# Ternary weights: rounding on GpSimd, then one sign pass on ScalarE in place of two clamping passes on GpSimd

## What was changed

GpSimd keeps the first pass, `raw * wrec + MAGIC`, which rounds. Its two clamping passes are gone. ScalarE applies its sign function to `raw - MAGIC`, one pass per quarter, after steps 4 and 6 of the units in which GpSimd rounds. ScalarE's absolute-value pass, which came after steps 3 and 6 of earlier units, now comes after steps 4 and 6. A clearing of the padding of the last weight moves to the next unit, and a constant -MAGIC is added.

```diff
+        magic_neg = sb("magic_neg", [P, 1], F32)
...
+        def act_ternary(act, w, q):
+
+            if w == 0 and q == 0:
+                act.wait_ge(magic_set, 2)
+            act.wait_ge(w_round[w], q + 1)
+            nc.scalar.activation(ternq(w, q), raw(w, q), ACT.Sign, bias=magic_neg[:]).then_inc(w_tern[w], 1)
+
...
-                if r in (3, 6):
+                if r in (4, 6):
                     for w in range(3):
                         if at - WEIGHT_SUMS[w] in (0, 1):
                             act_abs(act, w, 2 * (at - WEIGHT_SUMS[w]) + r // 6)
+                        if at - WEIGHT_ROUNDS[w] in (0, 1):
+                            act_ternary(act, w, 2 * (at - WEIGHT_ROUNDS[w]) + r // 6)
...
-        def pool_ternary(pool, w, q):
+        def pool_round(pool, w, q):
 
             if q == 0:
                 own_wait(pool, w_fac, w + 1)
             own_wait(pool, w_abs, 4 * w + 4)
             nc.gpsimd.tensor_scalar(raw(w, q), raw(w, q), wrec[:, w:w + 1], MAGIC, ALU.mult, ALU.add).then_inc(w_round[w], 1)
-            own_wait(pool, w_round[w], q + 1)
-            nc.gpsimd.tensor_scalar(ternq(w, q), raw(w, q), MAGIC, 1.0, ALU.subtract, ALU.min).then_inc(w_min[w], 1)
-            own_wait(pool, w_min[w], q + 1)
-            nc.gpsimd.tensor_scalar(ternq(w, q), ternq(w, q), -1.0, 1.0, ALU.max, ALU.mult).then_inc(w_tern[w], 1)
...
-                            pool_ternary(pool, w, q)
-                if at == WEIGHT_ROUNDS[1] + 1:
+                            pool_round(pool, w, q)
+                if at == WEIGHT_ROUNDS[1] + 2:
                     own_wait(pool, w_tern[1], 4)
+                    own_wait(pool, vg_ready, 2 * (at // 4) + 2)
                     nc.gpsimd.memset(XV[ILAST:P, 3, 2 * DQ - HID:2 * DQ], 0.0).then_inc(down_zero, 1)
...
+            g.memset(magic_neg[:], -MAGIC).then_inc(magic_set, 1)
```

More of the change, by code:

```diff
@@ L205, in build @@
         w_abs, w_tot, w_psum, w_fac, w_step = sem("w_abs"), sem("w_tot"), sem("w_psum"), sem("w_fac"), sem("w_step")
-        w_round, w_min, w_tern = ([sem(f"{name}{w}") for w in range(3)] for name in ("w_round", "w_min", "w_tern"))
+        w_round, w_tern = ([sem(f"{name}{w}") for w in range(3)] for name in ("w_round", "w_tern"))
         s_psum3 = sem("s_psum3")
@@ L777, in _ @@
                 act.wait_ge(w_tern[w], 4)
-            act.wait_ge(magic_set, 1)
             act_xq_copy(act, 0)
```

## The program it belongs to

```python
def bitlinear(x, w, scale):
    w_mean = jnp.mean(jnp.abs(w))
    w_q = jnp.clip(jnp.round(w / (w_mean + EPS)), -1.0, 1.0)
    w_eff = w_q * w_mean * scale
    return jnp.einsum('...i,oi->...o', x, w_eff)
...
x = x + _L0_attn_ref(_layernorm(x, axis=-1), L0_attn_w_q, ...)
# FFN of the layer norm of x:
xq = int4_quant(x)
gate = bitlinear(xq, w_gate, s_gate)
up = bitlinear(xq, w_up, s_up)
gate = jnp.square(jax.nn.relu(gate))
inter = int8_quant(up * gate)
return bitlinear(inter, w_down, s_down)
```

## The kernel as it stood

| what | value |
|---|---|
| time, median of three runs | 1050.96 us (1050.78 to 1052.41) |
| the profiled execution | 1049.26 us, its span 1046.9 us, granted TensorE clock 0.983 |
| TensorE busy | 956.8 us, 91% of the span |
| VectorE busy | 839.2 us, 80% |
| ScalarE busy | 764.9 us, 73% |
| GpSimd busy | 274.3 us, 26% |
| GpSimd L1152, multiply and round, one quarter | 1.41 us, x12 |
| GpSimd L1154, subtract and minimum, one quarter | 4.85 us (4.95 for the down weight), x12 |
| GpSimd L1156, maximum, one quarter | 4.85 us (4.95 for the down weight), x12 |
| chain that ended last | PE 60%, POOL 10%, ACT 9%, DVE 9%, issue 8% |

### Its profile

One profiled execution on the slowest core, in us unless ns is written; L12 is line 12 of the kernel. 1 busy time (PEld: TensorE's weight loads), 2 busy tenths in 40 slices (PEclk: granted clock), 3 DMA queues, 4 the chain that ended last, 5 costly groups with the idle time before them and its releaser, 6 DMA issues.

```text
span 1046.9 us, 16532 instructions
## 1 busy us (share of the span) xinstructions
PE 956.8 (91%) x5790; PEld 276.6 (26%) x5806; DVE 839.2 (80%) x1516; ACT 764.9 (73%) x1396; POOL 274.3 (26%) x321
## 2 busy tenths in 40 slices
PE   4799999999999999999989998899888998999997
PEld 3343222222222222222112221122111223444443
DVE  6597898888988888889878887789996245877774
ACT  5332788888888888898868887698886666776665
POOL 3500011101011010102991049601792220101110
PEclk9899999999999999999999999999999999999998
DMA  7300111121021123202122211141432002511000
GB/s 282 104 19 1 31 36 46 39 60 36 22 51 40 46 53 94 92 22 52 37 90 85 59 54 52 56 109 37 136 97 91 11 11 96 147 61 41 21 30 32
DMA packets 38040, 64.90 MB, mean 62 GB/s; under 512 B 3654, under 2 KB 19014, under 8 KB 37702
## 3 DMA queue, kind: packets, MB, share of 16 engines
q1 hardware_dynamic: 37958, 63.85, 20.8%
HBM read 42.27 MB, written 21.23 MB: 61 GB/s over the span
## 4 chain that ended last, share of the span: by engine, by line
PE 60%; POOL 10%; ACT 9%; DVE 9%; issue 8%; DMA 1%; SPq 1%; POOLq 0%; ACTq 0%; DVEq 0%
PE ps L429 16%; PE ps L373 12%; PE ps L351 7%; PE ps L408 7%; DVE mx L896 7%; PE ps L480 6%; PE ps L316 4%; PE ps L528 3%; PE ps L504 3%; POOL td L1154 2%; POOL tg L1154 2%; ACT PB L656 2%; POOL XV L1152 1%; ACT PB L738 1%; ACT nmT L667 1%
## 5 line engine op out<-in xcount | busy, mean ns | idle before, releaser
L896 DVE TENSOR_REDUCE mx<-ps 128x1 f32<-128x512 f32 x1024 | 643.7, 683 | 105.9 <-PE ps L373 105.6
L656 ACT ACTIVATE PB<-ps 128x512 f32<-128x512 f32 x1024 | 559.1, 596 | 135.9 <-PE ps L408 129.3
L373 PE MATMUL ps<-QK 48*128 48x512 f16 x1024 | 291.5, 387 | 31.5 <-DVE mx L896 25.8
L408 PE MATMUL ps<-QK 50*128 50x512 f16 x1024 | 291.6, 384 | 1.1 <-ACT XV L614 0.3
L429 PE MATMUL ps<-PB,Vg 128*32 128x512 f32 x2048 | 275.6, 611 | 0.0
L373 PEld LDWEIGHTS ps<-QK 48*128 48x128 f16 x1024 | 75.1, 93 | 370.1 <-DVE mx L896 296.3
L1129 POOL TENSOR_SCALAR nmb<-nm 128x16 f16<-128x16 f32 x32 | 6.5, 204 | 479.2 <-DVE nm L901 478.9
L351 PE MATMUL ps<-XV,wqk 128*128 128x512 f16 x384 | 112.2, 390 | 12.7 <-ACT nmT L667 12.0
L429 PEld LDWEIGHTS ps<-PB,Vg 128*32 128x32 f32 x2048 | 40.5, 108 | 109.0 <-ACT PB L656 78.8
L408 PEld LDWEIGHTS ps<-QK 50*128 50x128 f16 x1024 | 59.4, 94 | 34.9 <-ACT PB L656 20.2
L480 PE MATMUL ps<-wo,XV 128*128 128x512 f32 x128 | 61.0, 609 | 0.0
(11 more groups left out here) (128 smaller groups left out, 778.0 us busy)
## 6 DMA issues: line engine op xcount, KB each, us to landing
parts_d<-spl SPq DMA_DIRECT2D x64, 128.0 KB
att_d<-OS SPq DMA_DIRECT2D x32, 256.0 KB
QK<-parts_d SPq DMA_DIRECT2D x48, 128.0 KB, 4.7
QK<-parts_d SPq DMA_DIRECT2D x16, 256.0 KB, 4.6
XV<-att_d SPq DMA_DIRECT2D x2, 2048.0 KB, 9.9
QK<-rden_d SPq DMA_DIRECT2D x8, 512.0 KB, 6.8
wqk<-x SPq DMA_DIRECT2D x16, 256.0 KB, 3.8
out<-PB SPq DMA_DIRECT2D x16, 256.0 KB, 2.0
```

The lines of the kernel that those rows point to most:

```text
L373: nc.tensor.matmul(ps[:, at % S_BANKS, :], QK[rows, sup % 2, 2 * set_ + p, 0, half * HALF + qt * P:half * HALF + (qt + 1) * P], QK[rows, s ...
L408: nc.tensor.matmul(ps[:, T_BANK + n % T_BANKS, :], QK[rows, sup % 2, 2 * set_ + p, 1, kt * P:(kt + 1) * P], QK[rows, sup % 2, 2 * set_ + p ...
L656: nc.scalar.activation(PB[:, at % 3, 2 * (i % 2) + i // 2, :], ps[:, T_BANK + n % T_BANKS, :], ACT.Exp, scale=exp_reg).then_inc(probs, 1)
L896: nc.vector.tensor_reduce(mx[:, v % 2, idx, kh:kh + 1], ps[:, at % S_BANKS, :], AX.X, ALU.max).then_inc(s_used, 1)
```

## Timing with the edit

The kernel now needs 1.6% less time.

The changed kernel takes 1035.62 us (median of four, 1032.06 to 1036.2) against 1051.68 us before (median of four, 1050.78 to 1053.43). The ratio is 0.9838, with a 95% interval of 0.9812 to 0.9865. The profiled execution took 1035.73 us, its span 1034.0 us, at a granted TensorE clock of 0.992. GpSimd's busy time fell from 274.3 to 157.0 us, ScalarE's rose from 764.9 to 776.2 us, and TensorE's stays within 0.5 us (956.8 and 956.3 us).

The account below looks back on a forecast made before the run. TensorE paces attention, but GpSimd paces it where the change acts. Stalls and clock losses going (-18.6 us) plus twelve sign passes (+3.6 us) gave -15 us: 1036 us, range 1030 to 1043.

Parts of the forecast that it names:

- Why GpSimd falls behind: In two units per weight, GpSimd's 22 us of ternary work precedes the next split of row maxima; a unit lasts about 21.6 us.
- The stalls: In attention, TensorE's waits for the transposed maxima, 5.4, 5.2 and 3.0 us for the three weights, 13.6 us together, should go.
- The clock behind the stalls: In attention, TensorE's lower granted clock after three long stalls, estimated to lose about 5 us, should go too.
- The sign passes: In attention, twelve ScalarE passes over a quarter delay the exponentials by 0.3 us each, +3.6 us in all.
- The absolute-value pass one step later: In attention, moving ScalarE's absolute-value pass by one step costs nothing.
- The slower case: On ScalarE, each sign pass brings two table reloads of some 1.4 us, 34 us more, about 1069 us; slower 0.06.

## Review

### Why the prediction was right: late row maxima, not GpSimd's load

**Main cause.** In the kernel before, GpSimd worked on two quarters of a ternary weight before it split the next row maxima into their two half-precision parts. From one such split to the next it needed 26.3 us (494.32 to 520.64 us), in a unit that lasts 22.57 us where nothing is late. So the splits came late, and TensorE, whose program has the transpose of the split maxima ahead of the work behind it, stood still five times. That cost 19.0 us. The number comes from a kernel in which all three GpSimd passes stayed and only their order was changed, so that the splits came first: its attention, from a product ahead of the first ternary pass to one behind the last, was 19.0 us shorter (311.15 against 330.12 us), with GpSimd busy for 274.3 us in both executions, and it took 1030.2 us against 1052.2 us for the kernel before in the same runs. The change removes the same lateness by removing the passes, and pays 4.0 us for ScalarE's sign passes. The traces so give 15.0 us for the change in attention; the medians give 1051.68 - 1035.62 = 16.1 us.

**Why GpSimd falls behind.** The prediction set 22 us of ternary work against a unit of 8 key steps of 2.70 us, 21.6 us. Both sizes were off. The unit lasts 22.57 us. The two quarters took 23.0 us with the short pauses between passes (497.69 to 520.66 us), which alone would be late by 0.4 us. The other 3.4 us, the split itself and other small work ahead of the passes, were not in the prediction's account, and they make most of the 3.8 us by which GpSimd fell behind in this unit. That GpSimd falls behind was right, but the prediction's own figures put it only 0.4 us behind in a unit, too little for stalls of up to 4.4 us.

**The stalls.** The prediction took 13.6 us for TensorE's waits for the split maxima and said that all would go. In the changed kernel's trace none is left.

**The clock behind the stalls.** The prediction added about 5 us for lower granted clock, from one stretch at 0.66, as an estimate for three stalls. What the late splits cost beyond the waits is 19.0 - 13.6 = 5.4 us. The size held within 0.4 us, in part by luck, since the count didn't: four waits were followed by a low clock, not three. A wait of 1.9 us at the second weight belongs to them, as these stretches of the kernel before show (columns us, PE, PEld, DVE, ACT, POOL, PEclk, DMA share, GB/s), and the rows behind the waits of 3.3 and 3.0 us:

```profile
640.00:645.00 5.00, 2.63 (x19) 0.66 (x19) 2.88 (x6) 3.28 (x8) 4.22 (x7) 1.00 0.00 0
645.00:650.00 5.00, 4.94 (x23) 0.88 (x24) 2.62 (x5) 2.44 (x6) 4.81 (x3) 0.66 0.25 64
650.00:655.00 5.00, 5.00 (x36) 0.97 (x32) 4.55 (x8) 3.93 (x8) 4.81 (x2) 1.00 0.75 258
...
670.00:675.00 5.00, 3.33 (x18) 0.74 (x20) 1.88 (x3) 1.83 (x4) 3.01 (x7) 0.76 0.04 7
675.00:680.00 5.00, 5.00 (x34) 1.02 (x28) 3.45 (x7) 3.33 (x7) 0.00 (x0) 0.90 0.48 136
...
788.00:794.00 6.00, 4.93 (x26) 1.11 (x26) 3.15 (x6) 3.40 (x7) 2.91 (x4) 0.72 0.34 107
```

Behind the wait of 1.9 us TensorE is busy for 4.94 of 5 us at 0.66 of its full clock, and puts 23 matmuls through where the next 5 us at 1.00 hold 36. The fourth low stretch, behind the longest wait (4.4 us), stood at 0.66 over 6 us with 5.86 us busy; the wait of 1.0 us at 522 us has none behind it (1.00 from 522 to 528 us). As an estimate, busy time times the missing clock gives 1.7 us at 645 us, 2.0 us behind the longest wait, 0.8 + 0.5 us from 670 us and 1.4 us at 788 us, 6.4 us for the four, where 5.4 us were measured. That TensorE's clock has two levels, 1.2 and 2.4 GHz, and that recent idleness brings the lower one is what the Trainium skill says in "TensorE: Matmul & The Clock Gate", Part 1. The trace agrees for these four: each stands behind a wait of 1.9 to 4.4 us. It doesn't for every fall of the clock; the last section has one behind waits of at most 0.34 us. How much of the 5.4 us is the clock, and how much comes behind a stall in other ways, wasn't measured.

**The sign passes.** The prediction took the price from the nearest row, the absolute-value pass over the same quarter: 0.3 us each, 3.6 us in all. With the sign passes left out, a unit lasted 22.57 us instead of 23.26 us, and the twelve passes together came to 4.0 us. The mechanism is the one that was forecast (the pass takes 1.43 us, ScalarE's idle time absorbs some three quarters of it, the rest delays the exponentials), and the term was 0.4 us too small. The 0.3 us had been read from the second of a unit's two absolute-value passes. The first one of the unit costs 0.40 us, with either pass in the units looked at: it makes one key step 3.10 us long instead of 2.70 us (437.03 to 440.13 us for the absolute value before, 513.16 to 516.26 us for the sign). The passes never waited for GpSimd: ScalarE sat idle ahead of none of the twelve, and the first two roundings ended at 504.7 us, where the first pass began at 512.3 us.

**The absolute-value pass one step later** was said to cost nothing. A unit with two of them lasts 23.27 us in both kernels (431.62 to 454.89 us before, 435.85 to 459.12 us after, from product to product).

**The slower case**, a reload of ScalarE's tables around each sign pass, didn't come. The records of the changed kernel hold one table load in the whole execution, at the very start, as before:

```profile
L629 ACT ACT_TABLE_LOAD x1 | 1.3, 1283 | 0.7 <-PEq L1493 0.7
```

So the sign function ran among the exponentials without one. The Trainium skill says in "ScalarE: Activation LUTs", Table sets, that cheap functions such as the absolute value and the copy come along in every set; the trace has it so for the absolute value, and the sign too ran here beside the exponential without a load of its own.

**What the spans add.** The prediction's sum came out at its -15 us because two misses of 0.4 us cancel: -19.0 us instead of -18.6, +4.0 us instead of +3.6. The two profiled spans differ by 12.9 us and not by 15.0 us. The changed kernel's was 4.2 us behind at the start of attention, and 2.2 us faster behind attention; both are parts that the change hardly touches, and 4.2 - 19.0 + 4.0 - 2.2 = -13.0 us. In both the granted clock differs between the two executions; the last section has the rows. That the medians differ by 16.1 us, 1.1 us more than the attention explains, lies within the spread of the single times (1032.06 to 1036.2 and 1050.78 to 1053.43 us) and wasn't followed further.

### What to carry to other kernels

A small operation on an engine that is idle for three quarters of the time can still set the pace, if a long batch stands ahead of it in that engine's program order; look at what the bottleneck waits for, not at the busy share. Before work is moved to another engine, try its order: here three GpSimd passes with the urgent split put first had the whole 19.0 us, without the 4.0 us that the sign passes cost on ScalarE, as the traces show (the ranges of the times of the two kernels overlap). The price of a pass put between others on a nearly full engine can be read from a similar pass that is already there, as the lengthening of the whole unit around it, not as its own length of 1.43 us. Here two absolute-value passes lengthen a unit from 22.57 to 23.27 us, 0.35 us each, and the sign passes came to 0.33 us each.

### What the runs showed of the hardware that was not expected

TensorE's lower clock also came where no wait for GpSimd stood ahead of it. In the changed kernel's profile it fell at the start of attention. TensorE had been busy for 25.00 of the 25 us from 75 to 100 us, and from 100 us until the clock fell it waited for at most 0.34 us at a time (columns as above):

```profile
105.00:110.00 5.00, 4.37 (x21) 1.23 (x18) 4.09 (x9) 1.51 (x3) 0.20 (x1) 1.00 0.00 0
110.00:115.00 5.00, 4.53 (x18) 0.72 (x18) 3.66 (x7) 2.94 (x6) 1.18 (x4) 0.59 0.01 2
115.00:120.00 5.00, 4.86 (x22) 0.87 (x20) 2.67 (x4) 2.74 (x5) 0.00 (x0) 0.50 0.22 57
```

From 115 to 120 us it is wholly at the lower of the clock's two levels (0.50). In the kernel before the same stretch, with waits of the same length ahead of it, stood at 1.00:

```profile
110.00:115.00 5.00, 3.98 (x26) 1.07 (x28) 4.31 (x7) 3.79 (x8) 0.84 (x3) 1.00 0.00 2
115.00:120.00 5.00, 5.00 (x36) 0.97 (x33) 4.21 (x7) 3.67 (x7) 0.00 (x0) 1.00 0.66 142
```

The changed kernel was 0.7 us behind ahead of this stretch (107.54 against 106.87 us at the same three products for the row maxima) and 4.2 us behind it (122.41 against 118.20 us at the same product with the values), so some 3.5 us go with the fall. The profile of the kernel without sign passes showed the fall too (0.50 from 115 to 120 us), that of the reordered kernel did not (1.00).

The end of the execution differs in the same way. The last stretch of the kernel before (first fence) and of the changed kernel (second fence):

```profile
1000.00:1047.00 47.00, 39.33 (x197) 18.64 (x199) 27.01 (x67) 26.30 (x44) 1.84 (x4) 0.90 0.08 28
```

```profile
990.00:1034.00 44.00, 36.59 (x195) 17.99 (x197) 26.38 (x66) 25.67 (x43) 1.82 (x4) 1.00 0.08 31
```

From 850 to 900 us the kernel before stood at 0.97 as well, where the changed one stood at 1.00. A fixed price of the change is unlikely: the four executions of the changed kernel had spans of 1030.3 us at a mean clock of 0.997 and of 1033.7 to 1034.4 us at 0.987 to 0.992, and the reordered kernel's four went from 1025.4 us at 0.996 to 1032.9 us at 0.988. Only one execution of each kernel has a trace, so what decides it stays open. The fall at the start is about as large as the whole price of the sign passes, so that price had to be read from the steps in the traces and not from the medians.
